# Two chained cross-attention layers on one core: projection slots, the GELU's form, the opening's queues and the place of the dense group

## What was changed

In layer 0 the dense group goes from slot 3 to slot 1, behind the value products of the step. Key and query projections of the following batch get fixed earliest slots and deadlines (keys of layer 0 at slot 2 of the batch before, queries at 10, and so on). The rule that held MLP operations in pairs goes, and layer 1 takes up to four parts a slot. For the first three batches the GELU becomes: half of x with half its bias on ScalarE, a cubic in two VectorE operations, a tanh on ScalarE two slots later, and a last VectorE operation; the last batch keeps the single activation. In the opening, the writes of the high parts leave before the split is done, ScalarE's queue takes some of the writes and the first query read, an early exponential is put at ScalarE's start, and the context of batch 1 is loaded behind the first reads.

```diff
-BURST_AT, BURST = 3, 3
+BURST_AT, BURST = 1, 3
...
-SPACING = 10
+SPACING = 6
...
-    small += [(EVACUATE[n] + 5, "o", n) for n in range(len(UNITS))]
+    small += [(EVACUATE[n] + 3, "o", n) for n in range(len(UNITS))]
...
-        after = {"k0": lambda: [(("k1_1", b - 2), 14)] if b > 1 else [],
-                 "q0": lambda: [(("q0", b - 1), 12)], "v": lambda: [(("k0", b), 0)], "k1": lambda: [(("k0", b), 0)],
...
+                 "q0": lambda: [(("k0", b), 0), (("q0", b - 1), 12)], "v": lambda: [(("k0", b), 0)], "k1": lambda: [(("k0", b), 0)],
...
-                 "p": lambda: [(("f3", b), 1)] + [((f"p{i}", b), 0) for i in range(int(n[1]))], "c0": lambda: []}
+                 "p": lambda: [(("f3", b), 1 if b == B - 1 else GELU_AT[1] + 1)] + [((f"p{i}", b), 0) for i in range(int(n[1]))], "c0": lambda: []}
...
-              "k1": BATCH_SLOTS * b + 20, "c0": 40}.get(key, 0)
+        w = BATCH_SLOTS * (b - 1)
+        at = {"k0": w + 2, "q0": w + 10, "v": w + 16, "k1": w + 26 + 16 * (n == "k1_1") if b else 4, "c0": 40}.get(key, 0)
...
-        return {"k0": BATCH_SLOTS * b - 44, "q0": BATCH_SLOTS * b - 36, "v": BATCH_SLOTS * b + 16, "c0": 80,
-                "k1": BATCH_SLOTS * b + 56 if b < B - 1 else L1_SLOT + 56}.get(key, (ready(n, b) or 0) + (2 if n[0] in "awy" else 16))
+        w = BATCH_SLOTS * (b - 1)
+        return {"k0": w + 4, "q0": w + 16, "v": w + BATCH_SLOTS + 16, "c0": 80,
+                "k1": w + 36 + 16 * (n == "k1_1") if b else 40}.get(key, (ready(n, b) or 0) + (2 if n[0] in "awy" else 16))
...
-        used[op] = k + 1
-        bank_free[bank_of[op]] = k + 3
-        n, b = op
-        if n in ("f0", "f2") and k <= LAST_PV:
-            bank_free[bank_of[op]] = SLOTS * 2
-        if n in ("f1", "f3") and k <= LAST_PV:
-            other = (f"f{int(n[1]) - 1}", b)
-            used[other] = k + 1
-            bank_free[bank_of[other]] = k + 3
-
-    k, cut, held = 0, -SPACING, None
+        used[op] = k + 1 + (done == k)
+        bank_free[bank_of[op]] = used[op] + 2
...
-        while small and small[0][0] <= k and not held and (over or bank_free[next_bank(now and now[0])] <= k + 2):
+        while small and small[0][0] <= k and (over or bank_free[next_bank(now and now[0])] <= k + 2):
...
-            credit = 1 if over else 0 if k % BANKS == PV_AT else 3
+            credit = 1 if over else 0 if k % BANKS == PV_AT else 4
...
-                       and held in (None, op)
...
-                held = (f"f{int(op[0][1]) + 1}", op[1]) if op[0] in ("f0", "f2") and not over else None
+                done = k
...
+        HIGH = tuple(tuple(k for k in range(PAIRS) if part[k] == 0) for part in (K_PART, Q_PART))
+        LOW = tuple(tuple(k for k in range(PAIRS) if part[k] != 0) for part in (K_PART, Q_PART))
...
-                    sp.dma_start(queries0(b)[r, u0 * GH:u1 * GH, :],
-                                 qd[0][b, :, (g + u0) * GH:(g + u1) * GH, :]).then_inc(s, 16)
+                    if not (b == 0 and u0 == 0):
+                        sp.dma_start(queries0(b)[r, u0 * GH:u1 * GH, :],
+                                     qd[0][b, :, (g + u0) * GH:(g + u1) * GH, :]).then_inc(s, 16)
...
-            load_ctx(1)
             for i in range(FIRST):
-                write(i)
+                sp.wait_ge(s_hi, i + 1)
+                write_pairs(sp, i, HIGH[i])
+            parts_made(sp, 0)
+            write_pairs(sp, 0, LOW[0])
             read0(0, 0, 1, s_stu)
             read0(0, 1, UG, s_st0[0])
+            load_ctx(1)
             full(sp, "q0", 0)
...
+                for n, b in ops_at(t, FC):
+                    if b < B - 1:
+                        i = int(n[1])
+                        x, w = gelu_pair(i), u[:, i % 2, :]
+                        await_(dve, s_g, gelus(n, b) - 2)
+                        emptied(dve, b, n)
+                        chain.link(dve, dve.tensor_tensor(w, x, x, ALU.mult))
+                        dve.scalar_tensor_tensor(w, w, 1.0 / (4.0 * GELU_CUBE), x, ALU.add, ALU.mult).then_inc(s_gu, 1)
+                for n, b in ops_at(t - GELU_AT[1], FC):
+                    if b < B - 1:
+                        i = int(n[1])
+                        x, w = gelu_pair(i), u[:, i % 2, :]
+                        dve.wait_ge(s_gt, gelus(n, b))
+                        dve.scalar_tensor_tensor(x, w, 1.0, x, ALU.add, ALU.mult).then_inc(s_g, 1)
...
+                    if high and i < FIRST:
+                        ins.then_inc(s_hi, 1)
...
+            act.wait_ge(s_pinit, 2)
+            act.activation(early[:], halfm[:, 0:1], ACT.Exp)
...
+                    if (n, b) == ("v1", 0):
+                        parts_made(act, 1)
+                        write_pairs(act, 1, LOW[1])
+                    if (n, b) == ("v3", 0):
+                        written(act, ("k0", 0), ("q0", 0))
+                        for half in range(HALVES):
+                            g0 = half * UG * GH
+                            act.dma_start(queries0(0)[half_rows(half, H_ROWS), 0:GH, :],
+                                          qd[0][0, :, g0:g0 + GH, :]).then_inc(s_stu, 16)
...
-                            ins = act.activation(g[:, 2 * i + k, :], m[:, k * LQ:(k + 1) * LQ], ACT.Gelu_apprx_tanh,
-                                                 bias=c1("fcb", 2 * i + k))
+                            o, x = g[:, 2 * i + k, :], m[:, k * LQ:(k + 1) * LQ]
+                            if b == B - 1:
+                                ins = act.activation(o, x, ACT.Gelu_apprx_tanh, bias=c1("fcb", 2 * i + k))
+                            else:
+                                ins = act.activation(o, x, ACT.Identity, bias=fcbh[:, 2 * i + k:2 * i + k + 1], scale=0.5)
                         freed(ins, n, b)
+                for n, b in ops_at(t - GELU_AT[0], FC):
+                    if b < B - 1:
+                        i = int(n[1])
+                        act.wait_ge(s_gu, gelus(n, b))
+                        act.activation(u[:, i % 2, :], u[:, i % 2, :], ACT.Tanh, scale=GELU_SCALE).then_inc(s_gt, 1)
...
-                    if a == 0:
-                        emptied(pe, b, *(f"f{i}" for i in range(FT // 2)))
+                    if a == 0 and b < B - 1:
+                        pe.wait_ge(s_g, (b + 1) * len(FC))
+                    elif a == 0:
+                        emptied(pe, b, *FC)
```

More of the change, by code:

```diff
@@ L70 @@
 EPS = (1e-6, 1e-5, 1e-5)
+GELU_CUBE = 0.044715
+GELU_SCALE = 8.0 * GELU_CUBE * float(np.sqrt(2.0 / np.pi))
 UNITS = [(0, b, u) for b in range(B) for u in range(NU[0])] + [(1, b, u) for b in range(B) for u in range(NU[1])]
@@ L94 @@
 LN_AT = (2, 7, 10)
+GELU_AT = (2, 3)
 MAX_AT = 3
@@ L124, in ready @@
         last = {0: (b + 1) * NU[0] - 1, 1: L1_FIRST + (b + 1) * NU[1] - 1}
-        after = {"k0": lambda: [(("k1_1", b - 2), 14)] if b > 1 else [],
-                 "q0": lambda: [(("q0", b - 1), 12)], "v": lambda: [(("k0", b), 0)], "k1": lambda: [(("k0", b), 0)],
+        after = {"k0": lambda: [(("k1_1", b - 2), 10)] if b > 1 else [],
+                 "q0": lambda: [(("k0", b), 0), (("q0", b - 1), 12)], "v": lambda: [(("k0", b), 0)], "k1": lambda: [(("k0", b), 0)],
                  "a0": lambda: [(("o", last[0]), 2)] + ([(("q1", b - 1), 0)] if b else []), "w0": lambda: [(("a0", b), 1)],
@@ L130, in ready @@
                  "y2": lambda: [(("w1", b), LN_AT[0] + 3)], "f": lambda: [(("y2", b), 1)] + ([(("p1", b - 1), 0)] if b else []) + [((f"f{i}", b), 0) for i in range(int(n[1]))],
-                 "p": lambda: [(("f3", b), 1)] + [((f"p{i}", b), 0) for i in range(int(n[1]))], "c0": lambda: []}
+                 "p": lambda: [(("f3", b), 1 if b == B - 1 else GELU_AT[1] + 1)] + [((f"p{i}", b), 0) for i in range(int(n[1]))], "c0": lambda: []}
         key = n if n in after else n[:2] if n[:2] in after else n[0]
-        at = {"k0": BATCH_SLOTS * (b - 1) + 4, "q0": BATCH_SLOTS * (b - 1) + 8, "v": BATCH_SLOTS * (b - 1) + 16,
-              "k1": BATCH_SLOTS * b + 20, "c0": 40}.get(key, 0)
+        w = BATCH_SLOTS * (b - 1)
+        at = {"k0": w + 2, "q0": w + 10, "v": w + 16, "k1": w + 26 + 16 * (n == "k1_1") if b else 4, "c0": 40}.get(key, 0)
         for op, d in after[key]():
@@ L162, in finish @@
     def finish(op, k):
-        used[op] = k + 1
-        bank_free[bank_of[op]] = k + 3
-        n, b = op
-        if n in ("f0", "f2") and k <= LAST_PV:
-            bank_free[bank_of[op]] = SLOTS * 2
-        if n in ("f1", "f3") and k <= LAST_PV:
-            other = (f"f{int(n[1]) - 1}", b)
-            used[other] = k + 1
-            bank_free[bank_of[other]] = k + 3
-    k, cut, held = 0, -SPACING, None
+        used[op] = k + 1 + (done == k)
+        bank_free[bank_of[op]] = used[op] + 2
+    k, cut, done = 0, -SPACING, None
     while small or large or now:
         row = pieces.setdefault(k, [])
-        while small and small[0][0] <= k and not held and (over or bank_free[next_bank(now and now[0])] <= k + 2):
```

(57 more changed lines are left out.)

## The program it belongs to

```python
# layer 0: q = x@Wq+bq (32 heads of 8), k, v = ctx@Wk+bk, ctx@Wv+bv (8 heads of 8)
scores = einsum('bkgld,bksd->bkgls', q, k) * 8**-0.5 + mask
out = einsum('bkgls,bksd->bkgld', softmax(scores), v) @ Wo + bo
x = layernorm(out + x) * gamma + beta
# layer 1: q from layernorm(x)*ln1_w+ln1_b, k and v from ctx, 16 heads of 16
hidden = softmax(q k^T * 0.25, masked) v @ cproj_w + cproj_b + x
y = layernorm(hidden) * ln2_w + ln2_b
y = gelu(y @ fc_w + fc_b, approximate=True)      # tanh form, 1024 wide
out = hidden + y @ proj_w + proj_b
```

## The kernel as it stood

| | before |
|---|---|
| time, median of 3 | 522.18 us (521.6 to 524.24) |
| time of the profiled execution | 525.53 us |
| its span | 523.7 us |
| TensorE busy | 450.0 us (86%) |
| ScalarE busy | 306.4 us (59%) |
| VectorE busy | 302.9 us (58%) |
| chain that ended last | PE 65%, ACT 14%, DVE 7%, issue 5%, DMA 4%, SPq 3% |
| granted TensorE clock, mean | 0.935 of full |

### Profiler output for the unedited kernel

The page is one execution under the profiler, slowest core; times in us unless marked ns, Lnnn a source line. Parts: engine busy times, 40 slices in busy tenths (PEclk is TensorE's granted clock), DMA queues, the critical chain, the costliest instruction groups (busy, mean ns, idle before and its releaser), DMA issues.

```text
span 523.7 us, 7427 instructions
## 1 busy us (share of the span) xinstructions
PE 450.0 (86%) x2674; PEld 207.2 (40%) x2675; DVE 302.9 (58%) x558; ACT 306.4 (59%) x586; POOL 129.9 (25%) x216
## 2 busy tenths in 40 slices
PE   5769899998989989598999998788879997798857
PEld 3423332333332233122333235344535554466645
DVE  4546778767886759367777776957644670030120
ACT  3201577767676766377767766676586567676121
POOL 4412440222642434302255200521100200010010
PEclk9965999999997989789999999999998997898979
DMA  7683065013631533512251147333120000000000
GB/s 239 189 203 125 26 155 130 2 52 85 127 101 37 158 110 88 85 61 62 62 147 48 45 108 210 97 96 106 50 95 13 10 3 2 6 16 0 21 0 21
DMA packets 35291, 41.80 MB, mean 80 GB/s; under 512 B 4016, under 2 KB 30356, under 8 KB 34164
## 3 DMA queue, kind: packets, MB, share of 16 engines
q1 hardware_dynamic: 33996, 40.54, 27.9%
q10 hardware_dynamic: 1256, 0.74, 0.5%
HBM read 25.38 MB, written 15.60 MB: 78 GB/s over the span
## 4 chain that ended last, share of the span: by engine, by line
PE 65%; ACT 14%; DVE 7%; issue 5%; DMA 4%; SPq 3%; POOL 1%; POOLq 0%; ACTq 0%; DVEq 0%
PE sc L1028 13%; PE outp L1080 8%; PE st L1048 7%; PE misc L1185 6%; PE misc L1191 5%; ACT pt L921 5%; PE outp L1083 4%; PE st L1054 4%; PE misc L1111 4%; DVE mx L805 4%; PE misc L1104 3%; PE misc L1098 3%; PE misc L1133 3%; PE misc L1158 2%; DMA stack<-qd 2%
## 5 line engine op out<-in xcount | busy, mean ns | idle before, releaser
L805 DVE TENSOR_REDUCE mx<-sc 128x1 f32<-128x512 f32 x384 | 247.2, 684 | 130.3 <-PE sc L1028 128.5
L921 ACT ACTIVATE pt<-st 128x512 f32<-128x512 f32 x256 | 144.8, 602 | 79.8 <-PE st L1048 78.6
L1028 PE MATMUL sc<-stack 48*128 48x512 bf16 (+1 forms) x320 | 113.1, 414 | 17.2 <-DMA stack<-qd 12.3
L921 ACT ACTIVATE pt<-st,kmcol 128x512 f32<-128x512 f32 x128 | 85.2, 688 | 55.3 <-PE st L1054 54.8
L1048 PE MATMUL st<-stack 51*128 51x512 bf16 x256 | 90.4, 398 | 12.9 <-ACT pt L921 12.2
L1080 PE MATMUL outp<-pt,vs 128*9 128x512 f32 x512 | 69.8, 618 | 0.0
L1028 PEld LDWEIGHTS sc<-stack 48*128 48x128 bf16 (+1 forms) x320 | 23.0, 96 | 109.1 <-DVE mx L805 78.1
L715 POOL CAST mparts<-mx 128x16 bf16<-128x16 f32 x24 | 4.8, 199 | 233.7 <-DVE mx L805 233.7
L1185 PE MATMUL misc<-fT,wmlp 128*128 128x256 f32 x128 | 36.6, 428 | 3.4 <-ACT g L1000 2.0
L1083 PE MATMUL outp<-pt,vs 128*17 128x256 f32 x512 | 36.2, 398 | 0.8 <-ACT pt L921 0.8
L1048 PEld LDWEIGHTS st<-stack 51*128 51x128 bf16 x256 | 19.6, 94 | 40.7 <-ACT pt L921 31.5
(11 more groups left out here) (87 smaller groups left out, 469.6 us busy)
## 6 DMA issues: line engine op xcount, KB each, us to landing
qd<-parts SPq DMA_DIRECT2D x48, 128.0 KB
kd<-parts SPq DMA_DIRECT2D x48, 128.0 KB
ks<-kd SPq DMA_DIRECT2D x4, 800.0 KB
stack<-kd SPq DMA_DIRECT2D x4, 800.0 KB
stack<-qd SPq DMA_DIRECT2D x6, 384.0 KB, 7.0
cxT<-in_ctxT SPq DMA_DIRECT2D x4, 512.0 KB, 5.0
wmlp<-in_mask SPq DMA_DIRECT2D x1, 2048.0 KB, 8.5
qs<-qd SPq DMA_DIRECT2D x4, 400.0 KB
```

The costliest lines, as they stand in the source:

```text
L805: dve.tensor_reduce(mx[:, n % 2, c:c + 1], sc[k % SR][:], AX.X, ALU.max, negate=True).then_inc(s_sr, 1)
L921: act.activation(pt[:, s % 3, j, :], stb[k % TR][:], ACT.Exp, bias=bias).then_inc(s_ex, 1)
L1028: ins = pe.matmul(sc[k % SR][:], left, right, start=True, stop=not more)
```

## On the chip

Slower: a run takes 11.0% more time than it did.

The changed kernel takes 579.18 us (median; 574.27 to 586.34), the kernel before 521.89 us beside it: a ratio of 1.110, 95% interval 1.102 to 1.117. It is 57 us slower. The profiled execution has a span of 578.2 us. Times here are medians over all executions; ratios compare only executions of either kernel in the faster of two states, as some run a few per cent longer at a lower clock.

A forecast was written before the change was run, and what follows sets the result against it. TensorE, busy 86% of the span, was taken to bound the kernel, so gains are mainly its idle time: 4 − 1 + 7 + 7 + 2 − 9 = 10 us faster, about 512 us, range 498 to 528.

The forecast's parts named there:

- The mechanism: Slot 1: value products and dense group back to back, about 2.1 us; four slots behind run at ScalarE's 0.54 us each.
- that term: Loss from the dense group at slot 1: up to 0.8 us a step in some 40 steps, taken as 9 us.
- the relief: Several slot 1 steps already lost time to ScalarE's projections, which now fit under the stretch; loss taken as 9 us in all.
- the extreme: All 40 steps lose their 0.8 us, 32 us, against gains of 19 us: 535 us; chance of slower 0.19.
- The opening, 4 us less 1: Before the first scores: earlier writes over two queues and early table load gain 4 us; batch 1's later context may cost 1.
- The third batch's read, 7 us: Its 8.28 us read keeps TensorE waiting 6 us; keys and queries projected at slots 2 and 10 gain 7 us.
- The MLP, 7 + 2 us: ScalarE's table loads between GELU and exponential, 11.5 us, mostly vanish: 7 us; four parts a slot: 2 us more.

The follow-up runs named there:

- the part in layer 1: Kernel before with GELU by tanh and a VectorE cubic for batches 0 to 2, no pairs rule, up to four parts a slot: 512.10 us, ratio 0.976.

## Afterwards

### Why the prediction was wrong

The forecast was 10 us faster, 512 us, in a range of 498 to 528; the time was 579.2 us.

**The main cause is the place of the dense group.** With the group put back from slot 1 to slot 3 of a step and nothing else edited, the changed kernel took 525.5 us instead of 579.2; with the group put at slot 1 alone, the kernel before took 588.2 us instead of 521.9. The mechanism had been named rightly: behind the stretch of value products and group the four slots run at the pace of the exponentials through two banks. At full clock a step with six query matmuls in its group took at least 4.38 us at slot 1, and 3.55 to 4.32 at slot 3; with exponentials of half the columns the run of four slots fell from 1.92 to 1.49 us.

**The step that failed is the relief that was set against that term.** The prediction took 0.8 us in 40 steps, 32 us, as the extreme, and cut it to 9 us because some steps already lost time to ScalarE's projections, which would now fit under the stretch. They do not fit under it. In this step of the changed kernel ScalarE splits a query projection (`parts` and `pf`; start, us, engine, line, operation, idle before):

```profile
299.91 0.70 PE L1164 MATMUL misc<-fT,wq 128*128 128x256 f32 x2
...
301.00 0.60 ACT L960 ACTIVATE pt<-st 128x512 f32<-128x512 f32 x1 [1.36 <-PE st L1108]
301.49 0.83 ACT L990 ACTIVATE parts<-misc,colq 128x256 bf16<-128x256 f32 x2
...
302.20 0.85 ACT L990 ACTIVATE pf<-misc,colq 128x256 f32<-128x256 f32 x2
...
303.60 0.39 PE L1108 MATMUL st<-stack 51*128 51x512 bf16 x1 [1.27 <-ACT pt L960]
```

ScalarE is idle for 1.36 us under the stretch. Its order of work has the split behind the first exponential of the run, so the split delays the others, and TensorE waits another 1.27 us for a bank. The step takes 4.98 us. It is the last of three that hold batch 1's queries of layer 1, with the same eight matmuls and four transposes in either kernel, all at full clock: in the kernel before they took 3.52, 3.12 and 3.91 us, in the changed one 3.48, 4.39 and 4.98. That is 2.30 us more, 0.77 a step: the loss came whole on top of what these steps already lost to ScalarE, with nothing paid back.

The count was too small as well. With the residual's wait taken out of both kernels, layer 0 took 297.7 us with the group at slot 1 and 237.4 at slot 3: 60 us. In the kernel before, the move to slot 1 alone made layer 0 51 us longer. Of the 64 steps 55 have work at slot 1, not 40: 44 a part of a dense operation, and 11 more the small transposes of finished outputs alone, which moved there too (steps of 3.48 us or more, against 2.89 or more at slot 3). A loss that the rows give for one step should have been multiplied by all steps that have it, and relief subtracted only if a row shows it. The clock, next, was no term of the sum at all.

**TensorE's clock belongs to that loss.** After a wait of TensorE the same eight matmuls can take nearly twice as long. In the chain of the changed kernel, TensorE stands idle for 1.37 us, waiting for ScalarE, up to 195.9 us; the granted clock is 1.00 (2.4 GHz) from 191 to 196.7 us, 0.50 (1.2 GHz) from 196.8 to 200, and 1.00 again from 200.2:

```profile
191.22 0.97 PE outp L1140 x8
192.19 1.81 PE misc L1193 x6
...
194.89 0.58 ACT oT L967
195.47 0.12 ACT vs L972
195.59 0.29 ACT vs L973
...
196.81 1.82 PE outp L1140 x8
```

Over layer 0 the mean granted clock was 0.91 with the group at slot 1 (later bias additions, 297.7 us) and 0.99 at slot 3 (237.4 us, with the earlier context too). A mean of 0.91 is 18% of 297.7 us at the lower level, 54 us, and half of that, 27 us, would be lost if TensorE had worked all that time; at 0.99 it is 2 us. So at most some 24 us of those 60 can be the clock's, as an estimate from these two rows. The Trainium skill, "TensorE: Matmul & The Clock Gate", section "A second HAM failure mode: psum-queue depth-cycling", tells of short idles between groups of matmuls that make the clock go to and fro; this trace agrees in kind, with 0.91 against 0.99. No run separated clock and waits: shorter exponentials shortened the waits and raised the clock (to 0.96) together. But two traces bound the clock's part from below. The kernels with the group at slot 1, with the bias additions early and late, have the same work in each step, and the lower clock fell on different steps. With each step taken from the trace in which it was shorter, the 64 steps add up to 285.8 us instead of 301.4 with the additions late. That is 16 us, of which 2 to 3 have to be taken off, as the kernel with slot 3 had some low clock too. So of the 60 us, by these estimates, some 13 to 24 are the clock's, and the larger part is waits at full clock.

**A wait of 13 us was not foreseen.** The changed schedule moved batch 1's output projection from slot 180 to 194, behind slot 184, at which GpSimd waits for a residual that is only loaded after that projection; the row maxima that TensorE needed next stood behind this wait in GpSimd's order, and TensorE waited 13.3 us. With the bias additions 12 slots behind that projection the kernel took 566.0 us instead of 579.2. The prediction looked at what the order does for keys and queries, not at who waits in order behind the operations that it displaces.

**The gains were mostly sized too high.**
- The opening, 4 us less 1: the first score came 2.2 us earlier (28.4 against 30.5 us; runs with the old opening had it at 26.9 and 27.2 too, so the gain is no more than the spread), but the first value product only 0.6 us, since the context of batch 1 now comes late. Alone in the kernel before, the opening measured 523.5 against 522.7 us. The give-back was in the sum, as 1 us; it was all of it. With the group at slot 3, the old order of the projections and the context loaded early, the first value product came at 54.8 us; with the old opening and only the part in layer 1 it came at 59.2, and from there on the two traces took equally long (450.4 and 450.0 us). So the 4 us were there without the late context, as far as one trace of each shows it.
- The third batch's read, 7 us: the step with it did fall from 11.47 us to 5.54 in the changed kernel. But with the old order put back into the version with the group at slot 3, the bias additions later and the context earlier, the time was 508.7 us against 510.3, each in its own session, and the two traces were equally long: layer 0 lost 4.3 us without the new order, and opening, layer 1 and tail gained as much.
- The MLP, 7 + 2 us: layer 1 and tail are 7.3 us shorter in the changed kernel, close to the 9, but by luck. With the group back at slot 3 they are 3.0 us shorter than before, and the whole part in layer 1, put alone into the kernel before, shortened them by 3.9; the rest of the 7.3 came with slot 1, at a mean granted clock of 0.98 in that stretch instead of 0.94, and why was not tried. The tanh form alone shortened it by 3.3 us. That no load is left between exponentials and tanh agrees with the Trainium skill, "ScalarE: Activation LUTs", section "Table sets: the hidden batching unit", which has the two in one set: two loads instead of ten here.

So the 57 us come apart in this order: with the bias additions later the changed kernel took 566.0 us, 13.2 less; with the group at slot 3 and the context earlier as well it took 510.3, another 55.7 less, of which some 3.5 us lie ahead of the first value product (57.8 against 61.3 us). What is left is 14 us faster than the kernel before, which took 524.4 us beside it.

**The change held a gain.** With the group at slot 3, the bias additions later and the context earlier, the rest of the change took 510.3 us, ratio 0.974 (0.965 to 0.983); with the old order of the projections too, 508.7 us, ratio 0.982 (0.976 to 0.987) in its own session. The part in layer 1 alone, in the kernel before, gave as much: 512.1 us, ratio 0.976 (0.967 to 0.985); by the traces 3.9 us of that lie in layer 1 and tail, 6.7 in layer 0, and 3.9 in an opening that this part does not change, which is spread.

### What to carry to other kernels

When one engine feeds two others through a few banks, what counts is the longest stretch in which it does something else: two stretches of 1 us with two slots between them cost nothing here (TensorE was busy all 3.12 us of such a step), one of 2.5 us made a step with six query matmuls 4.38 us long where 3.55 was possible. Take such a loss per step from a row, multiply it by all steps that have it, and subtract relief only where a row shows it: ask where in the other engine's order the work stands that is to hide. When an operation is moved, look for what other in-order queues have placed behind it, not only for what it feeds.

### What the runs showed of the hardware that was not expected

The clock added to short waits. Nearly the same matmuls of layer 0 kept TensorE busy for 220.9 us at a mean granted clock of 0.99 and for 256.6 us at 0.90, in one case with 16.5 us (group at slot 3, bias additions later, context earlier) and in the other with 53.8 us of idle time (the changed kernel). Of these 36 us the clock can explain 28 at most, by the same estimate as above; the rest is not explained. Executions of the unchanged kernel in one session, too, differ by it: 514.75 us at a mean clock of 0.953, 521.41 us at 0.941. So a difference of 3 us needs many runs of this kernel, or the steps of a trace, most of which, at full clock and with the same work, agree within 0.02 us from run to run.
